# Query steps computed for a pair of head groups and placed by DMA into three buffers, in a two-layer attention and expert kernel

### What does this kernel compute?

```python
xq = _ada_ln(x_q, t_vec, Wss_q, bss_q)
xkv = _ada_ln(x_kv, t_vec, Wss_kv, bss_kv)
q = (xq @ Wq + bq).reshape(B, Lq, nh, dh)
...
scores = jnp.einsum('bqhd,bkhd->bhqk', q, k) / jnp.sqrt(jnp.float32(dh))
attn = jax.nn.softmax(scores, axis=-1)
out = jnp.einsum('bhqk,bkhd->bqhd', attn, v).reshape(B, Lq, H)
return x_q + (out @ Wp + bp)
```

### Which lines change?

It has five parts.

1. **Wide steps.** `hi` and `low` are done once for a pair of head groups: ScalarE writes the high part of the whole bank, 128x512, to a staging tile `qhi`, and VectorE the rest to `qlo`.
2. **Placing by DMA.** SyncE places the parts of each head group in its query tile: four transfers from `qhi` (HI and HI2, two slices each) and two from `qlo` (LO), each of 32 partitions x 2 KB. `rows` waits for all six (`placed`). The next pair's `hi` and `low` wait until both head groups of this pair are placed, since there is one `qhi` and one `qlo`. GpSimd's copy and the 15 DMA copies HI to HI2 are gone.
3. **Three query tiles**, `xq[g % 3]`: the placing of a head group waits for the last key tile of the head group three before, where it was two before.
4. **Row products over 96 rows**: `rows` leaves the SHIFT block out, so the clearing of it (L576 once, L606 14 times) and its semaphore are gone.
5. **Key blocks of the second batch**: GpSimd's four pieces of `second` are done by VectorE. ScalarE's two stay.

Both order strings are new; no step is added or taken away in them (391 steps in the first, 332 in the second, as before). Tiles that only filled space make room for the new ones. In the diff "..." marks what is left out, `L1_ORDER` among it.

```diff
+        xq2 = sb("xq2", (P, 2, CT), F32R, l0)
...
-        sb("pad_h", (P, KC, KC, P), F32, l0)
...
-        sb("pad_l", (P, KC, KC, P), F32, l0)
...
-        xq = sb("xq", (P, 2, 2, CT), F32R, l0)
+        xq01 = sb("xq", (P, 2, 2, CT), F32R, l0)
+        xq = (xq01[:, 0], xq01[:, 1], xq2[:])
...
+        qlo = sb("qlo", (P, CT), F32R, l0)
...
+        def placed(g):
+            return q_r[g % 3], 96 * (g // 3 + 1)
...
         EARLY_ORDER = (
-            "sqscQQfrPbPIJfVVRIfbgRfJcRQfRrnfSRQfRnKfRrKrKKPRKSfIPJfbKA"
-            "KKRIfyKRfKRxJRA"
-            "SbRgsfKxRKKsKRKfPIPnRfSJyyA"
-            "fxRKfKRKfKRInKfJRSbA"
-            "yPPRuyKKRyKKIsRKzuRSxJuA"
-            "RwKRKuzKRzKIsKRSwJA"
-            "bfKKRPgKKIRPKRwRSJzfA"
-            "RwKRKKRKIKRSJfA"
-            "KRKnPuKKRPnzIKRwRSJuxA"
-            "RKKuzRKxKuRIKzwRSJtmA"
-            "KsRKmsRtKPKIRKPRSfA"
-            "KKJRwKRKIKzRJfRSA"
-            "RPuRKKuzKRPuRKKSLwIA"
-            "KKJfzKRKuKRIwzRJfRSA"
-            "RmRtKKwRKKzlwRKSfNlwKKNFA"
-            "KCKCKEWEA"
-            "tmmWuCCtzmuTtEwmTWzmWwEuttmzTTuwpmzowtt"
+            "scscqQQrfbrbgIPJPQfJVfVPRIfnRPQIRnRSfRJRJrfKRKKrRSKKbRfKRKKKbRxIfRssSxA"
+            "RfPKPIRKJfKgRyA"
+            "PKfRKfKSJRfRnIA"
+            "RfKRfKSPKnRJIKyfKRyKfxfRKfyKbRfJA"
+            "SsfRKuKRxuKRKzuKRKsywyzRKSzIbIPPRgA"
+            "JKJRfRKPKSuKRwnKRfxRA"
+            "KnRPKsSImIKRJtzKxKRA"
+            "RKKwRsSKA"
+            "RKKuPJRKIuKzRwuKKRPSzuRJIA"
+            "RJKKwKRKPKRmIRSKtwRA"
+            "KLRtmKA"
+            "RKIPzKRmJtSKRA"
+            "RfKRKwSKRKzuKRIA"
+            "RuKwRzuSKJKzwuKRlzKwRfKKRA"
+            "KRSKflKNwzKNKwFKA"
+            "KKCCEA"
+            "WfmWuCCEtTzmuwtWmEzTmWuwtmEtzTTuwmptzotw"
...
             def hi(g):
...
-                if g:
-                    sp.wait_ge(qh_r, 2 * g + 2)
-                    sp.dma_start(xq[HI2, g % 2].bitcast(F32), xq[HI, g % 2].bitcast(F32)).then_inc(q2_r, 16)
+                sp.wait_ge(qh_r, g // 2 + 1)
+                if g >= 3:
+                    sp.wait_ge(st_d, (GH + 1) * (g - 2))
+                for s_ in range(2):
+                    for rows_ in (HI, HI2):
+                        sp.dma_start(xq[g % 3][rows_, s_].bitcast(F32), qhi[pair_rows(g, s_)].bitcast(F32)).then_inc(q_r[g % 3], 16)
+            def low(g):
+                sp.wait_ge(ql_r, g // 2 + 1)
+                if g >= 3:
+                    sp.wait_ge(st_d, (GH + 1) * (g - 2))
+                for s_ in range(2):
+                    sp.dma_start(xq[g % 3][LO, s_].bitcast(F32), qlo[pair_rows(g, s_)].bitcast(F32)).then_inc(q_r[g % 3], 16)
...
-            walk(EARLY_STEPS, {"hi": hi, "prep": prep})
+            walk(EARLY_STEPS, {"hi": hi, "low": low, "prep": prep})
...
-            g_.memset(xq[SHIFT].bitcast(F32), 0.0).then_inc(xq_0, 1)
-            pool.wait_ge(xq_0, 1)
...
-                if k == GH and g + 2 < GR:
-                    pool.wait_ge(st_d, (GH + 1) * (g + 1))
-                    g_.memset(xq[SHIFT, g % 2].bitcast(F32), 0.0).then_inc(xq_0, 1)
-                    pool.wait_ge(xq_0, g + 2)
...
             def hi(g):
...
-                    for s_ in range(2):
-                        pool.wait_ge(qh_r, s_ + 1)
-                        g_.tensor_copy(xq[HI2, 0, s_, :], xq[HI, 0, s_, :]).then_inc(q2_c, 1)
-                        pool.wait_ge(q2_c, s_ + 1)
+                    pool.wait_ge(qh_r, 1)
...
-            def row_keys(b, g0, g1, j):
-                g_.tensor_scalar(kr[b][:, g0:g1, LK * j:LK * j + LK], kc[b][:, g0:g1, j // 2, 0:LK], sm("mkey", j), None,
-                                ALU.mult).then_inc(kr_r, 1)
-            def tail_keys(b, g0, g1, s_):
-                g_.tensor_tensor(kt[b][:, g0:g1, s_, :].rearrange("p g (j n) -> p g j n", j=GH),
-                                kc[b][:, g0:g1, s_, P:KP].unsqueeze(2).broadcast_to([P, g1 - g0, GH, 32]),
-                                sm("mtail", GH * s_, GH).unsqueeze(1).unsqueeze(3).broadcast_to([P, g1 - g0, GH, 32]),
-                                ALU.mult).then_inc(kt_r, 1)
-            def second(i):
-                pool.wait_ge(prep_r, 1 + PI[("k", 1)])
-                pool.wait_ge(k2_r, 2 * NG)
-                pool.wait_ge(kr_r, 2 * NG)
-                pool.wait_ge(kt_r, 2 * NG)
-                if i < 2:
-                    row_keys(1, 0, NG, i)
-                    pool.wait_ge(kr_r, 2 * NG + i + 1)
-                elif i >= GH:
-                    tail_keys(1, 0, NG, i - GH)
-                    pool.wait_ge(kt_r, 2 * NG + i - GH + 1)
             def shift(g):
...
+                if g >= 3:
+                    pool.wait_ge(st_d, (GH + 1) * (g - 2))
...
-                    g_.tensor_copy(xq[SHIFT, g % 2].rearrange("p s (q a t) -> p s q a t", q=TJ, a=TJ)[:, :, :, a, :],
-                                   nt[r, g % 2].unsqueeze(1).broadcast_to([32, 2, TJ, 32])).then_inc(sh_r, 1)
-                pool.wait_ge(sh_r, TJ * (g + 1))
-            def shift(g):
-                pool.wait_ge(nt_r, g + 1)
-                for a in range(TJ):
-                    r = slice(32 * a, 32 * a + 32)
-                    g_.tensor_copy(xq[SHIFT, g % 2].rearrange("p s (q a t) -> p s q a t", q=TJ, a=TJ)[:, :, :, a, :],
+                    g_.tensor_copy(xq[g % 3][SHIFT].rearrange("p s (q a t) -> p s q a t", q=TJ, a=TJ)[:, :, :, a, :],
...
             def hi(g):
...
+                if g % 2:
+                    return
...
-                if g >= 2:
-                    act.wait_ge(st_d, (GH + 1) * (g - 1))
-                for s_ in range(2):
-                    r, at = pair_rows(g, s_), bias_of("bq", g, s_)
-                    A(xq[HI, g % 2, s_, :], B_P[0][r, :], ACT.Identity, bias=small[r, at:at + 1]).then_inc(qh_r, 1)
+                if g:
+                    act.wait_ge(*placed(g - 2))
+                    act.wait_ge(*placed(g - 1))
+                A(qhi[:], B_P[0][:, :], ACT.Identity, bias=sm("bqw", g // 2 % KC)).then_inc(qh_r, 1)
...
             def keys(g, k):
...
+            def second(i):
+                dve.wait_ge(prep_r, 1 + PI[("k", 1)])
+                dve.wait_ge(k2_r, 2 * NG)
+                if i < 2:
+                    row_keys(1, 0, NG, i)
+                elif i >= GH:
+                    tail_keys(1, 0, NG, i - GH)
...
             def low(g):
...
-                if g >= 2:
-                    dve.wait_ge(st_d, (GH + 1) * (g - 1))
-                for s_ in range(2):
-                    dve.wait_ge(qh_r, 2 * g + s_ + 1)
-                    r, at = pair_rows(g, s_), bias_of("bq", g, s_)
-                    V.scalar_tensor_tensor(xq[LO, g % 2, s_, :], B_P[0][r, :], small[HI, at:at + 1], xq[HI, g % 2, s_, :],
-                                           ALU.add, ALU.subtract).then_inc(ql_r, 1)
+                if g % 2:
+                    return
+                if g:
+                    dve.wait_ge(*placed(g - 2))
+                    dve.wait_ge(*placed(g - 1))
+                dve.wait_ge(qh_r, g // 2 + 1)
+                V.scalar_tensor_tensor(qlo[:], B_P[0][:, :], sm("bqw", g // 2 % KC), qhi[:], ALU.add, ALU.subtract).then_inc(ql_r, 1)
...
             def uz(n):
...
-                    pe.wait_ge(ql_r, 4 * p)
+                    pe.wait_ge(ql_r, p)
...
-                    pe.wait_ge(ql_r, 2 * g + 2)
-                    if g:
-                        pe.wait_ge(q2_r, 16 * g)
-                    else:
-                        pe.wait_ge(q2_c, 2)
+                    pe.wait_ge(*placed(g))
...
-                if q == 0:
-                    pe.wait_ge(xq_0, max(g, 1))
...
-                    ins = mm(B_S[s][:, 0:2 * LK], xq[:, g % 2, s, P * q:P * q + P],
-                             kr[c // CPB][:, gi, 2 * LK * s:2 * LK * (s + 1)], start=True, stop=True)
+                    ins = mm(B_S[s][:, 0:2 * LK], xq[g % 3][0:96, s, P * q:P * q + P],
+                             kr[c // CPB][0:96, gi, 2 * LK * s:2 * LK * (s + 1)], start=True, stop=True)
...
             def keys(g, k):
...
-                    terms = [(kr[b][:, gi, LK * k:LK * k + P], xq[:, g % 2, k // 2, :])]
+                    terms = [(kr[b][:, gi, LK * k:LK * k + P], xq[g % 3][:, k // 2, :])]
...
-                    terms = [(kt[b][:, gi, s, :], xq[:, g % 2, s, :]) for s in range(2)]
+                    terms = [(kt[b][:, gi, s, :], xq[g % 3][:, s, :]) for s in range(2)]
...
```

More of the change, by code:

```diff
@@ L373, in build @@
             "R": [("rows", g, q) for g in range(GR) for q in range(TJ)],
-            "g": [("rsqrt", c) for c in range(1, NC)],
             "n": [("norm", c, h) for c in range(1, NC) for h in range(2)],
@@ L395, in build @@
             "o": [("router", c) for c in range(NC)],
+            "H": [("hidden", c, m) for c in range(NC) for m in HORD],
             "B": [("bias", c, e) for c in range(NC - 1) for e in range(E)] + [("bias", NC - 1, e) for e in (0, 2, 1)],
-            "H": [("hidden", c, m) for c in range(NC) for m in HORD],
```

(60 more changed lines are left out.)

80 lines of the change are left out of this document (15 added, 65 removed).

### What does the profiler show before the change?

How to read it: one execution, slowest core, us unless ns; L and a number is a source line. 1 busy time by engine, 2 the same in 40 slices (tenths; PEclk the granted TensorE clock), 3 DMA queues, 4 the chain that set the end, 5 groups by cost and what they waited for, 6 DMA issues and landing times.

```text
span 429.2 us, 6959 instructions
## 1 busy us (share of the span) xinstructions
PE 412.2 (96%) x2319; PEld 320.5 (75%) x2319; DVE 327.2 (76%) x830; ACT 210.8 (49%) x372; POOL 197.9 (46%) x306
## 2 busy tenths in 40 slices
PE   7988799899999999999999999999999999999995
PEld 5766456565656676656788988898888888888885
DVE  7799897897887898699958886786767775545463
ACT  3846756675675564545324625553256453223210
POOL 4143878788582251101466225336234532355245
PEclk9999999999999999999999999999999999999999
DMA  7912223122201000001100000010000010001001
GB/s 276 402 65 94 98 80 100 37 51 72 70 19 47 28 12 15 0 2 43 40 0 2 0 2 1 2 49 2 1 2 1 2 51 0 2 0 49 2 2 50
DMA packets 8179, 18.94 MB, mean 44 GB/s; under 512 B 1008, under 2 KB 2544, under 8 KB 8016
## 3 DMA queue, kind: packets, MB, share of 16 engines
q1 hardware_dynamic: 7200, 15.55, 10.9%
q0 software_dynamic: 656, 2.29, 2.0%
q10 hardware_dynamic: 288, 0.66, 0.4%
HBM read 13.97 MB, written 2.10 MB: 37 GB/s over the span
## 4 chain that ended last, share of the span: by engine, by line
PE 84%; DVE 6%; ACT 3%; issue 3%; POOL 2%; DMA 2%; SPq 0%; POOLq 0%; DVEq 0%; ACTq 0%
PE bank L1383 52%; PE pair L1383 16%; PE pair L1521 3%; PE bank L1555 3%; PE bank L1552 3%; DVE nm L1122 2%; DMA wss_sb<-in_wss 2%; DVE xq L1139 1%; PE bank L1403 1%; POOL xq L671 1%; PE bank L1567 1%; ACT pt L858 1%; PE bank L1658 1%; PE bank L1578 1%; ACT xq L849 1%
## 5 line engine op out<-in xcount | busy, mean ns | idle before, releaser
L724 POOL TENSOR_TENSOR hs<-hid,hs 128x512 fp32r<-128x512 f32 x48 | 63.1, 1317 | 90.0 <-DVE hs L1301 89.9
L927 ACT ACTIVATE hid<-bank,ab 128x512 f32<-128x512 f32 x56 | 38.5, 689 | 90.9 <-PE bank L1383 63.7
L1383 PE MATMUL bank<-nx,w1h 128*128 128x512 f32 x224 | 71.5, 400 | 0.0
L1383 PE MATMUL pair<-w2h,hs 128*128 128x256 f32 x384 | 70.9, 284 | 0.0
L1383 PEld LDWEIGHTS pair<-w2h,hs 128*128 128x128 f32 x384 | 60.6, 189 | 1.7
L1122 DVE TENSOR_REDUCE nm<-pair 128x4 f32<-128x616 f32 x64 | 51.0, 796 | 12.3 <-PE pair L1521 11.2
L1383 PE MATMUL pair<-w2l,hs 128*128 128x256 f32 x192 | 54.2, 282 | 0.0
L858 ACT ACTIVATE pt<-bank 128x512 f32<-128x512 f32 x72 | 40.8, 598 | 20.0 <-PE bank L1383 19.5
L1301 DVE CAST hs<-hid 128x512 fp32r<-128x512 f32 x48 | 24.0, 506 | 27.7 <-PE pair L1383 16.6
L1383 PEld LDWEIGHTS bank<-nx,w1h 128*128 128x128 f32 x224 | 39.5, 189 | 7.3 <-DVE m_ev L1203 0.5
L1383 PE MATMUL bank<-nx,w1l 128*128 128x512 f32 x112 | 44.2, 394 | 0.0
(11 more groups left out here) (217 smaller groups left out, 880.4 us busy)
## 6 DMA issues: line engine op xcount, KB each, us to landing
xq<-xq SPq DMA_DIRECT2D x15, 128.0 KB, 2.3
stage<-in_w1n POOLq DMA_DIRECT2D x7, 256.0 KB, 3.2
w1e_sb<-in_w1e SPq DMA_DIRECT2D x1, 1792.0 KB, 7.0
x_sb<-in_x SPq DMA_DIRECT2D x3, 512.0 KB, 9.1
stage<-in_w1a SPq DMA_DIRECT2D x3, 512.0 KB, 10.7
stage<-in_ew2T SPq DMA_DIRECT2D x3, 512.0 KB, 3.9
out_x<-x_sb SPq DMA_DIRECT2D x3, 512.0 KB, 2.7
wss_sb<-in_wss SPq DMA_DIRECT2D x2, 512.0 KB, 6.8
```

The lines of the kernel that those rows point to most:

```text
L724: g_.tensor_tensor(hs[:, q % 3, 1, :], hid[:, (M1 * c + HORD.index(m)) % 2, :], hs[:, q % 3, 0, :], ALU.subtract).then_inc(hl_r, 1)
L927: A(hid[:, n % 2, :], B_H[n % 2][:, :], ACT.Silu, bias=ab1[:, m, c // CPB:c // CPB + 1]).then_inc(h_r, 1)
L1383: ins = mm(dst, a, b_, start=first and i == 0, stop=last and i == len(terms) - 1, skip_group_check=free)
```

### How fast was the old version?

| | |
|---|---|
| Runs, median (lowest to highest) | 431.04 us (430.56 to 431.45) |
| The profiled execution's own time | 431.06 us |
| Its span | 429.2 us |
| Busy of the span: TensorE, VectorE, ScalarE, GpSimd | 412.2, 327.2, 210.8, 197.9 us |
| Granted TensorE clock, mean | 0.999 |
| Layer 0's first and last row product start | 24.7 and 171.4 us |

### What was expected?

Layer 0 was taken as bound by the alternation of TensorE and VectorE, with `hi` and `low` in each round; layer 1 by full TensorE. Terms -9.5 - 3.0 + 1.4 + 1.5 + 0 = -9.6 us gave 421.5 us from 431.06, range 414 to 432.

### Faster or slower?

Faster: a run takes 1.5% less time than it did.

The changed kernel took 424.31 us (median of four runs, 422.89 to 426.42), the kernel before 430.8 us beside it. The ratio is 0.9853, 95% interval 0.9807 to 0.9898: 6.5 us or 1.5% faster. The forecast was 421.5 us, range 414 to 432.

What follows compares the result with a forecast made beforehand.

Steps and rivals of the forecast that it cites:

- The reason given for `hi` and `low`: Layer 0: both are in each round because their buffer is released only by the last key tile two head groups before.
- Wide steps, -9.5 us: Layer 0: `low` (6.4 us) and `hi` (3.1 us) leave the path, made once per pair into staging tiles ahead of the products.
- Placing, 0 us: Layer 0: six issues and the last landing take 5.4 us, hidden behind usually three row tiles, 6.9 us of cover.
- The upper end: Layer 0 placing: the dearer end of the 0 us term, 1 us.
- One sign of being right: Layer 0 chain after the change: no DMA into the query tiles in it.
- three signs of being wrong: Layer 0: DMA ending waits of `rows`; landings over 3 us; ScalarE or VectorE idle before `hi` or `low` until a DMA.
- Rival D: Layer 0 placing late: slower, each us beyond the 6.4 us cover costs 13 us; 438 us at 0.9 us an issue; chance 0.16.
- SHIFT copies, -3.0 us: Layer 0: without clearing they follow the transpose at once and are mostly covered; half of their 5.9 us on the path.
- Key blocks, +1.4 us: Second batch: GpSimd's four pieces cost VectorE 4 x 0.69 = 2.8 us, half of it on the path.
- Start, +1.5 us: Head group 0: six transfers must land first, so the first maximum comes 1.0 to 1.9 us later.
- B: Layer 0: VectorE is the bound and its whole relief shows, 16.6 us, about 414.5 us; chance 0.15.
- C: Layer 0: TensorE is nearly full, so only the stretch to 100 us gains; 1.7 us, about 429.4 us; chance 0.15.

Runs made afterwards that it cites:

- e2: Kernel before, own orders, with only three query tiles, no SHIFT clearing and row products over 96 rows: 430.17 us, ratio 0.9989.
- e9: Changed kernel with `low` alone narrow again, four instructions of 32x512 into the same staging tile: 445.33 us, ratio 1.0354.
- e1: Changed kernel with both order strings of the kernel before; wide steps, DMA placing and three buffers stay: 450.28 us, ratio 1.0453.
- e7: Changed kernel with `hi` and `low` both narrow again, four instructions of 32x512 each into the same staging tiles: 447.07 us, ratio 1.0375.
- e5: Changed kernel with two of six placing transfers (HI and LO, first slice only), not computing the reference: 421.86 us, ratio 0.9805.
- e11: Changed kernel again with nothing altered, for a second profile: 424.60 us, ratio 0.9860.
- e4: Changed kernel with each placing transfer split into two halves, twelve issues in place of six, same bytes: 469.99 us, ratio 1.0915.
- e3: Changed kernel with part 5 undone, the four `second` key-block pieces on GpSimd again: 422.69 us, ratio 0.9837.
- e8: Changed kernel with e3's edit, HI2 of head groups 4 and 8 from ScalarE's queue, last weight piece behind head group 9: 424.10 us, ratio 0.9853.
- e12: Changed kernel with one small VectorE product into an unused tile behind each of the 64 maxima: 427.00 us, ratio 0.9909.
- e10: Changed kernel with `hi` alone narrow again, four instructions of 32x512 into the same staging tile: 440.61 us, ratio 1.0226.

### Why was the prediction right, and where it was off?

**Direction and place: right; two thirds of the size.** The loop's period was forecast at 8.4 to 8.6 us, the first transpose near 35 and the last near 163; measured 8.6, 34.4 and 163.0. Layer 1 kept its time. Of the forecast's 9.6 us 6.5 came. Term by term against the -7.5 of the span, the start was 1.8 us better than taken and the end 2.2 us worse; that these two nearly cancel is luck.

**The reason given for `hi` and `low`: wrong in one part.** The prediction said that they are part of each round because their buffer is released late. e2 releases it earlier and nothing changes.

**Wide steps, -9.5 us: the duration right, the reason half told.** 0.685 and 0.746 us for 128 partitions, as taken. The loop gained 9.3 us, of a sum of its terms of 11.1 (-9.5 - 3.0 + 1.4). But I read `low` as something that leaves the path because the queries are made ahead. e9 shows that being ahead isn't enough: made ahead and narrow, `low` costs 20.7 us more. The place in the string and the width are needed together. Without the lead (e1) the changed mechanics lose 20 us on before; without the width (e7) they lose 16.6; the buffers alone (e2) give nothing. No share of the 6.5 us can be given to a single part.

**Placing, 0 us: a term mis-sized.** Six issues at 0.59 us (0.51 taken) and 2.0 us of landing (2.3 taken) come near the 5.4 us taken, and mostly hide; but e5 gets 2.7 us back by leaving four of six out. The upper end that I named was 1 us. One sign of being right fails in e11 (no transfers in the chain of layer 0), and three signs of being wrong are there: row products that wait for transfers (1.9 and 0.2 us), ScalarE idle for 2.8 us in front of `hi` until a transfer landed, and single landings of 3.9 and 3.1 us. They are small here. Rival D was the right danger: in e4 the waits are what it counts, and the lower clock comes on top.

**SHIFT copies, -3.0 us.** They are gone from the listed chain. What this gave alone was not measured. That the clearing in front of them gave nothing is shown by e2.

**Key blocks, +1.4 us: not shown.** 2.8 us of VectorE work as estimated; e3 gives 1.9 us, within its uncertainty, and e8 with the same edit gives no such gain.

**Start, +1.5 us: wrong, by 1.8 us.** The start in e11, as in the earlier trace rows:

```profile
21.23 0.67 ACT L827 ACTIVATE qhi<-bank,small_sb 128x512 fp32r<-128x512 f32 x1
...
21.93 3.14 SPq L553 DMA_DIRECT2D xq<-qhi  x4
...
24.40 0.75 DVE L1127 SCALAR_TENSOR_TENSOR qlo<-bank,small_sb,qhi 128x512 fp32r<-128x512 f32 x1
...
25.18 2.43 SPq L561 DMA_DIRECT2D xq<-qlo  x4
...
27.98 0.45 PE L1502 MATMUL pair<-keys,xq 96*128 96x308 f32 x2
...
28.69 0.79 DVE L1109 TENSOR_REDUCE nm<-pair 128x4 f32<-128x616 f32 x1
```

The first product comes 3.3 us later than before, the first maximum 2.4 us later, more than the 1.0 to 1.9 us forecast; yet the first transpose is 0.3 us earlier, since work that stood between the maxima had been done before.

**The end of layer 0, no term: the step that was missing.** The new string runs row tiles further ahead of key tiles, 2.1 tiles where it was 0.75. 2.2 us more lie behind the last maximum. The runs show that this goes with the string alone: from the last transpose to layer 1 it is 29.7 or 29.8 us in the three kernels with the old one (before, e1, e2), and 31.9 or 32.0 us in all the others, narrow or wide, slow or fast. Behind the last row tile the new string has seven key tiles, the old one six, so what is ahead at the front is probably what is left over at the back. With -0.3 in place of +1.5 at the start and +2.2 at the end, the loop's -9.3 makes the measured -7.5 of the span.

**The rivals.** B (VectorE's amount of work is the bound) falls with e12. C falls with the period, which went down with TensorE no less busy. D didn't happen here; 3.5 us of further delay bring it (e4).

**Open.** Whether the new string alone, on the old narrow steps, would gain: that order asks for queries before their old buffer is free, so it wasn't tried. How much of e1, e4, e7, e9 and e10 is the lower clock and how much the wait itself was not separated by an experiment. An upper bound can be estimated from the profiles, as the span times what is missing from the mean granted clock: 448.4 x 0.016 = 7.2 us of 26.7 over e11's span in e1, 467.5 x 0.043 = 20.1 of 45.8 in e4, 443.5 x 0.019 = 8.4 of 21.8 in e9. The executions of e10 agree: the fastest took 436.86 us at a mean clock of 1.000, still 12.3 us over e11, and the slowest 443.13 us at 0.982. No version tested that computes everything is shown to be faster than the changed kernel; e3 is the nearest.
